# Turning a norm's scale and shift into rows by VectorE blocks, and applying them on GpSimd

## What was changed

VectorE turns `next_norm` (now 128x32, of which eight columns are used) in blocks of 32x32, so that each block of 32 tokens stands along the free dimension; four transfers of eight runs of 128 bytes store it. The row in memory and its load are as before. GpSimd, after its addition to the output, waits for the row and the transposed input and does both passes; VectorE waits for them ahead of the mix. In the tile ahead of the loop, the statistics of the next tile stand some instructions earlier.

```diff
-        next_norm = sb("next_norm", [P, 2, NB])
+        next_norm = sb("next_norm", [P, BLOCK])          # BLOCK = 32
+        next_rows = sb("next_rows", [P, BLOCK])
...
-                sp.wait_ge(pool_rstd.sem, pool_rstd.at(t - 1, 1))
+                sp.wait_ge(dve_rows.sem, dve_rows.at(t))
                 stand_alone(sp, spare, t)
-                st_norm.add(sp.dma_start(norm_rows.rearrange("a (k b p) -> p (a k) b", k=2, p=P), next_norm[:], allow_slow_non_contiguous=True))
+                for k in range(P // BLOCK):
+                    st_norm.add(sp.dma_start(norm_rows.rearrange("a (j k q) -> (a j) k q", j=2 * NB, q=BLOCK)[:, k, :],
+                                             next_rows[k * BLOCK:k * BLOCK + 2 * NB, :]))
...
-            def scale_x(t):
-                dve.wait_ge(ld_xT.sem, ld_xT.at(t))
-                dve.wait_ge(ld_norm.sem, ld_norm.at(t))
+            def next_to_rows(t):
+                dve.wait_ge(pool_rstd.sem, pool_rstd.at(t, 1))
+                dve_rows.add(dve.transpose(next_rows[:], next_norm[:]))
+            def carry_on(t):
                 link(WHOLE, dve.tensor_copy(seq[:, :, :, 0:1], carry_x[:]))
-                link(WHOLE, dve.tensor_tensor(now, by_seq(mix_r[:]), row_scale, ALU.mult))
-            def shift_x(t):
-                settle(WHOLE, t)
-                link(WHOLE, dve.tensor_tensor(now, now, row_shift, ALU.add))
+                dve.wait_ge(pool_x.sem, pool_x.at(t))
                 settle(WHOLE, t)
                 link(WHOLE, dve.tensor_copy(carry_x[:], seq[:, :, :, SEG:SEG + 1]))
...
                 t1(i, 0)
-                scale_x(t)
                 prod(i, 2)
...
                 prod(i, 4)
-                shift_x(t)
                 prod(i, 5)
                 lo01(i, 1)
                 t23(i, 0)
                 prod(i, 6)
+                carry_on(t)
                 mix_difference(WHOLE, t)
...
                 finish(i, 1, 1)
+                next_to_rows(t)
                 rest_x2(WHOLE, t)
...
+            def normal_x(t):
+                pool.wait_ge(ld_xT.sem, ld_xT.at(t))
+                pool.wait_ge(ld_norm.sem, ld_norm.at(t))
+                stand_alone(pool, spare, t)
+                pool_x.add(pool.tensor_tensor(now, by_seq(mix_r[:]), row_scale, ALU.mult))
+                pool.wait_ge(pool_x.sem, pool_x.at(t, 1))
+                pool_x.add(pool.tensor_tensor(now, now, row_shift, ALU.add))
...
             with pool.Fori(1, NT - 1) as i:
+                normal_x(i + 1)
                 tile_deviation(i + 1, 2)
                 next_deviation(i + 1)
                 add_out(i)
```

More of the change, by code:

```diff
@@ L146, in build @@
     X_AFTER = 19
-    DVE_EXTRA = 4
+    DVE_EXTRA = 6
+    BLOCK = 32
     assert vectors.shape[1] == 5 * DC + 4 * HC and w_ffn.shape[1] == 2 * W12 + 2 * HH + W3
@@ L343, in build @@
         WHOLE = Mixing(ctx, nc, DC, range(n_seq), HALVES, SEG, [BANK[b] for b in (6, 7, 6, 7)], by_block(norm[:]),
-                       Chain(ctx, nc, "dve_chain", 38), Chain(ctx, nc, "pool_chain", 2), ahead=1, seqs_ahead=0, like=FIRST[0])
+                       Chain(ctx, nc, "dve_chain", 36), Chain(ctx, nc, "pool_chain", 2), ahead=1, seqs_ahead=0, like=FIRST[0])
         pe_a, pe_b, pe_half, pe_w3 = (tally(n, k) for n, k in (("pe_a", HC), ("pe_b", HC), ("pe_half", HALF_STEPS), ("pe_w3", 2)))
@@ L367, in build @@
         ld_xT = tally("ld_xT", 1, 16, ahead=-2)
-        st_norm = tally("st_norm", 1, 16, ahead=-2)
+        st_norm = tally("st_norm", P // BLOCK, 16, ahead=-2)
+        dve_rows = tally("dve_rows", 1, 1, ahead=-2)
         ld_norm = tally("ld_norm", 1, 16, ahead=-2)
+        pool_x = tally("pool_x", 2, 1, ahead=-2)
         st_out = tally("st_out", n_seq, 16, ahead=0)
@@ L1970, in _ @@
             lo_plain(T1, dve_loG12, 7)
+            next_statistics(1)
             set_flag(3)
@@ L1973, in _ @@
             finish(0, 1, 0)
+            next_to_rows(1)
             rest_x2(WHOLE, 1)
-            next_statistics(1)
             finish(0, 2, 1)
@@ L2108, in next_deviation @@
             def next_deviation(t):
-                deviation(WHOLE, t, dve_var.sem, dve_var.at(t, 2), pool_rstd.add, (next_var, next_mean), (next_norm[:, 0, :], next_norm[:, 1, :]))
+                deviation(WHOLE, t, dve_var.sem, dve_var.at(t, 2), pool_rstd.add, (next_var, next_mean), (next_norm[:, 0:NB], next_norm[:, NB:2 * NB]))
+            def normal_x(t):
[5 more added lines that the diff above has]
+                pool_x.add(pool.tensor_tensor(now, now, row_shift, ALU.add))
             def hi_plain(l, row, s):
@@ L2139, in _ @@
             pool.memset(carry_q[:], 0.0)
+            pool.memset(next_norm[:], 0.0)
             pool.memset(x_late[:, :, 0:1], 0.0).then_inc(late_x, 1)
```

## The program it belongs to

```python
x_prev = jnp.pad(x[:, :-1, :], ((0, 0), (1, 0), (0, 0)))   # x is the layer norm of the input here
xk = x * time_mix_k + x_prev * (1.0 - time_mix_k)          # the same for xv and xr
k = jnp.einsum('btd,ed->bte', xk, W_k)                     # the same for v and r
wkv = _wkv_scan(k, v, time_decay, time_first)
x = x_in + jnp.einsum('btd,ed->bte', r * wkv, W_o)
...
h = silu(_tlin(x, w1_w, w1_s)) * _tlin(x, w2_w, w2_s)      # x is the layer norm of the sum here
h = gelu(_tlin(h, h1_w, h1_s))
h = gelu(_tlin(h, h2_w, h2_s))
return x_sum + _tlin(h, w3_w, w3_s)
```

## Baseline

| | before |
|---|---|
| median of 3 runs | 1563.61 us (1560.7 to 1564.35) |
| profiled execution: time, span | 1560.13 us, 1558.4 us |
| mean granted TensorE clock | 0.979 |
| TensorE matmul busy | 1489.7 us (96%) |
| VectorE busy | 1135.4 us (73%) |
| ScalarE busy | 998.8 us (64%) |
| GpSimd busy | 99.6 us (6%) |
| store of the row, share of the chain that ended last | 10% |
| load of the row, share of that chain | 4% |

### Profiler output for the unedited kernel

The page is one execution under the profiler, slowest core; times in us unless marked ns, Lnnn a source line. Parts: engine busy times, 40 slices in busy tenths (PEclk is TensorE's granted clock), DMA queues, the critical chain, the costliest instruction groups (busy, mean ns, idle before and its releaser), DMA issues.

```text
span 1558.4 us, 27977 instructions
## 1 busy us (share of the span) xinstructions
PE 1489.7 (96%) x10236; PEld 1330.0 (85%) x10236; DVE 1135.4 (73%) x1585; ACT 998.8 (64%) x1525; POOL 99.6 (6%) x127
## 2 busy tenths in 40 slices
PE   8997999999999999998999989999999998989998
PEld 7987897988979789797897978979798897978998
DVE  6784877768787686876858778587776877768655
ACT  7884664757647576575765747567476664757655
POOL 1111000010100101001010010100001010010100
PEclk9999999999999999999999999999999999999999
DMA  9978474765737568375673756747566473755653
GB/s 352 385 284 212 163 254 84 241 149 177 244 101 249 117 202 224 114 254 109 208 207 135 244 118 203 202 146 242 110 219 171 164 253 86 248 137 188 197 171 134
DMA packets 119038, 300.02 MB, mean 193 GB/s; under 512 B 24160, under 2 KB 55520, under 8 KB 117216
## 3 DMA queue, kind: packets, MB, share of 16 engines
q1 hardware_dynamic: 110848, 291.75, 55.7%
q0 software_dynamic: 8160, 7.87, 7.5%
HBM read 265.44 MB, written 33.09 MB: 192 GB/s over the span
## 4 chain that ended last, share of the span: by engine, by line
PE 72%; DMA 14%; DVE 6%; issue 3%; ACT 3%; POOL 1%; DVEq 0%; SPq 0%; POOLq 0%; ACTq 0%
PE acc L710 24%; PE acc L708 24%; PE att L601 10%; DMA norm_rows<-next_norm 10%; DMA norm<-norm_rows 4%; PE att L640 3%; PE acc L682 3%; DVE blocks L1692 2%; PE acc L683 2%; PE acc L837 2%; PE acc L839 2%; ACT blocks L1146 1%; DVE stats L1474 1%; ACT op_hi L1106 1%; POOL next_norm L2097 1%
## 5 line engine op out<-in xcount | busy, mean ns | idle before, releaser
L708 PE MATMUL acc<-op_hi,ring 128*128 128x256 f32 x3360 | 811.5, 286 | 0.5 <-issue 0.5
L710 PE MATMUL acc<-op_lo,ring 128*128 128x256 f32 x3360 | 789.4, 279 | 0.0
L708 PEld LDWEIGHTS acc<-op_hi,ring 128*128 128x128 f32 x3360 | 632.3, 188 | 19.0 <-issue 17.6
L710 PEld LDWEIGHTS acc<-op_lo,ring 128*128 128x128 f32 x3360 | 633.6, 189 | 11.3 <-issue 10.0
L1706 DVE TENSOR_TENSOR op_lo<-blocks,op_hi 128x1024 fp32r<-128x1024 f32 (+2 forms) x271 | 339.7, 1269 | 79.5 <-ACT op_hi L1106 72.7
L1106 ACT ACTIVATE op_hi<-blocks 128x1024 fp32r<-128x1024 f32 (+2 forms) x263 | 284.5, 1093 | 141.3 <-DVE blocks L1701 83.9
L682 PE MATMUL acc<-x_hi,w_rnd 128*128 128x512 f32 x420 | 183.0, 436 | 58.5 <-DVE blocks L1692 58.5
L683 PE MATMUL acc<-x_lo,w_rnd 128*128 128x512 f32 x420 | 179.5, 427 | 0.0
L682 PEld LDWEIGHTS acc<-x_hi,w_rnd 128*128 128x128 f32 x420 | 85.6, 204 | 92.3 <-DVE blocks L1692 73.1
L1102 ACT ACTIVATE fresh<-acc,vec 128x512 f32<-128x512 f32 x105 | 71.3, 683 | 122.7 <-DVE blocks L1692 70.8
L1146 ACT ACTIVATE blocks<-acc,vec 128x256 f32<-128x256 f32 x268 | 104.9, 476 | 68.1 <-PE acc L710 60.8
(11 more groups left out here) (214 smaller groups left out, 1900.7 us busy)
## 6 DMA issues: line engine op xcount, KB each, us to landing
ring<-scratch SPq DMA_DIRECT2D x426, 512.0 KB, 4.2
scratch<-stage SPq DMA_DIRECT2D x11, 1024.0 KB, 12.2
stage<-in_w_ffn SPq DMA_DIRECT2D x10, 1024.0 KB, 10.6
x_in<-in_x SPq DMA_DIRECT2D x32, 256.0 KB, 4.6
out<-x_next SPq DMA_DIRECT2D x30, 256.0 KB, 4.6
out<-mix_v POOLq DMA_DIRECT2D x30, 256.0 KB, 8.9
mix_r<-in_x_T SPq DMA_DIRECT2D x14, 512.0 KB, 10.0
norm<-norm_rows SPq DMA_DIRECT2D x14, 512.0 KB, 3.8
```

The source lines that it names most:

```text
L708: pe.matmul(out, act(w), act(op_hi[:, k, c, :]), start=(begins and c == 0 and m % 2 == 0), stop=False, skip_group_check=True)
L710: mm = pe.matmul(out, act(w), act(op_lo[:, k, c, :]), start=False, stop=(c == QC - 1), skip_group_check=True)
```

## On the chip

Change in run time: -5.8%.

The changed kernel takes 1472.61 us (median of 4 runs, 1470.77 to 1474.81) against 1563.63 us: 91 us less, a ratio of 0.9422 with a 95% interval of 0.9403 to 0.944. The profiled execution has a span of 1470.2 us and a mean granted clock of 0.999, against 1558.4 us and 0.979.

What follows compares the result with a forecast made beforehand. TensorE was taken to bound the kernel (96% busy), losing most in each loop tile's gate stage; 46.5 us of wait plus 23.5 us of clock made 70 us saved, or 1494 us, range 1478 to 1522.

Steps and rivals of the forecast that it cites:

- All of that wait should go, whatever the transfer takes, as long as GpSimd ends before the mix needs it.: Gate stage of loop tiles: taking the row out of VectorE's order among the first seven products saves 46.5 us of wait.
- the sharing: GpSimd's passes beside VectorE's work: if sharing slows GpSimd by half, VectorE waits a few us at the mix.
- the first layer's steps give the mix several us: At the mix: if VectorE waits a few us there for GpSimd, the first layer's steps still keep TensorE fed.
- some 2 us a tile could come back as a wait for the projections, 1522 us: Behind the mix: with GpSimd slowed, part of the gain returns as TensorE's wait for the projections, giving 1522 us.
- The last tile, which has no row to wait for, waits 0.8 us.: Model for loop tiles after the change: 0.8 us of product wait stays in each, so 58.5 - 0.8 - 14 x 0.8 = 46.5 us saved.
- Clock: 14 x 12 x 0.14 = 23.5 us.: After the gate stage's wait: clock 0.86 over 12 us against 1.00 in the last tile; recovering it saves 23.5 us.
- GpSimd in time: Ahead of the mix: two GpSimd passes take 4.7 us, row about 624, GpSimd ends at 629, VectorE at mix about 632.

## Review

### Why the prediction was wrong, although its direction was right

**The main cause.** TensorE lost its time in the gate stage because the row came after VectorE had asked for it. What brought it back is the store as 32 runs of 128 bytes: with the new store alone, and both passes on VectorE at their old places, the kernel took 1471.8 us, against 1472.6 us for the whole change and 1563.6 us before. The store, which is waited for before the load is issued, then needs 3.06 us instead of 12.25 us in the tiles shown.

**"All of that wait should go, whatever the transfer takes, as long as GpSimd ends before the mix needs it."** As the cause, this step failed. It credited the later place and GpSimd, not the store. GpSimd with the old store took 1514.4 us, and the old kernel with VectorE's passes merely moved behind the seventh product took 1499.5 us; TensorE then waited 32.7 and 24.0 us for ScalarE's copy of the first projection. With GpSimd and the old store, VectorE found GpSimd done in 12 of 14 loop tiles, and the wait came back all the same: GpSimd's passes had slowed VectorE's own operations ahead of the mix, two of them from 1.22 us each to 1.5 to 3.5 and 3.2 us. The prediction had let the sharing slow GpSimd and not VectorE. The eighth product of the gate stage stands behind the mix, and TensorE is held once it starts over about 18 us after the first (in 28 tiles its lateness less TensorE's wait gave 18.0 to 18.3 us); in most tiles of the changed kernel it starts after 17.2 us. That is far tighter than the prediction's reading, that the first layer's steps give the mix several us. The caveat that some 2 us a tile could come back as a wait for the projections, 1522 us, has the size of what GpSimd with the old store then gave, 32.7 / 14 = 2.3 us a tile and 1514.4 us, but by the other cause.

**"The last tile, which has no row to wait for, waits 0.8 us."** This was a misread row, and the error that mattered most to the number. The 0.8 us was read from the stretch from 1400 to 1558 us, which began inside the gate stage of the last loop tile. TensorE's timeline of the kernel before shows whose wait it was:

```profile
1397.43 0.79 PE L682 MATMUL acc<-x_hi,w_rnd 128*128 128x512 f32 x1 [3.28 <-DVE blocks L1692]
...
1401.91 0.50 PE L682 MATMUL acc<-x_hi,w_rnd 128*128 128x512 f32 x1 [0.81 <-DVE blocks L1692]
```

The second wait, at 1401.91 us, is behind the shift pass of a tile that had a row; the last tile, whose first product came at 1480.57 us, waited for no product. So no 0.8 us a tile had to stay: the wait fell by 58.1 us, not 46.5 us.

**"Clock: 14 x 12 x 0.14 = 23.5 us."** This takes 14 tiles, 12 us of each and 0.14 of the clock lost there. The mechanism was right; the size was that of one tile, and too small. Stretches of 20 us around the gate stage of the kernel before, and one between two of them (columns: length, busy time of TensorE, weight load, VectorE, ScalarE and GpSimd, granted clock, share of DMA, GB/s):

```profile
621.00:641.00 20.00, 16.32 (x72) 12.62 (x71) 12.85 (x17) 7.70 (x11) 0.20 (x1) 0.91 0.27 43
641.00:716.00 75.00, 75.00 (x556) 68.36 (x555) 57.66 (x81) 52.62 (x80) 4.82 (x6) 1.00 0.70 219
716.00:736.00 20.00, 16.08 (x63) 12.21 (x62) 13.55 (x18) 8.30 (x11) 0.35 (x1) 0.83 0.26 44
```

The tile read lost 20 x 0.09 = 1.8 us, the next one 20 x 0.17 = 3.4 us. Over the span the same matmuls were busy 28.3 us less in the changed kernel. In the first of these stretches matmuls of 512 columns start 0.43 us apart behind the wait that ends at 632.56 us, at the lower level of 1.2 GHz, and 0.23 us apart from 637.37 us on, at 2.4 GHz again. The Trainium skill, in "TensorE: Matmul & The Clock Gate", Part 1, says that activity releases the throttle and that idle periods bring it back; the trace agrees, 0.83 and 0.91 beside waits and 1.00 between.

With the two sizes put right the sum is 58.1 + 28.3 = 86.4 us instead of 70 us, against 88.2 us between the profiled spans and 91.0 us between the medians.

**GpSimd in time.** This held. Two passes were estimated at 4.7 us and measured 2.43 + 2.56 = 5.0 us; the row was expected about 3.4 us after the first product, and GpSimd could start on it 2.0 us after it. It just was not needed for the gain. Against VectorE's 1.22 us a pass on GpSimd takes twice as long. The Trainium skill, in "GPSIMD Engine Reference", section 3.1, gives 1.96 times for a two-input addition; the rows agree.

**Not tried.** In the changed kernel the statistics of the next tile also stand earlier in the tile ahead of the loop, and no run had this move alone. It bears on the first loop tile, which waited 8.9 us before. There the load of the row was issued 10.4 us after the tile's first product; in two runs with the move and the old store 7.1 and 7.7 us after it; in the changed kernel 0.3 us before it. So about 3 us came with the move and 7.5 to 8 us with the store.

### What to carry to other kernels

Before work is moved to another engine because of a wait, look at what ended the wait: here the other engine got only part of the gain and slowed its neighbour where it ran late, while making the transfer's runs contiguous got all of it. When a wait is taken out of one place, work out the next place's deadline in the same clock (here the eighth product, about 18 us after the first), because a late input goes on being late there. And before a stretch without the cost is taken as the model of what remains, check that its edges do not cut into the work of its neighbour.

### What the runs showed of the hardware

In the kernel before, a store of 4 KB as 1,024 single numbers from 128 partitions held the load behind it back for 9.8 to 12.3 us in all 14 tiles; after a turn of 0.20 us on VectorE, four transfers of eight runs did so for 2.6 to 5.5 us, together with their issue. The Trainium skill, "DMA: Bandwidth & Descriptors", Rules for kernel authors, says that a non-contiguous last dimension becomes one descriptor per element; the profile agrees, with 24,160 packets under 512 bytes before and 10,496 after. The transfers beside it also landed sooner with the new store, the addition to the output in 4.3 instead of 8.9 us, though no wait of TensorE in the runs with the old store was put down to it.

GpSimd's passes slow some of VectorE's. One group of VectorE operations, by form, in the kernel after (count, busy us and mean ns, idle us before):

```profile
L1700 DVE TENSOR_TENSOR blocks<-blocks 128x512 f32<-128x512 f32 x30 | 39.8, 1326 | 0.5
```

The same group in the kernel with the new store alone:

```profile
L1707 DVE TENSOR_TENSOR blocks<-blocks 128x512 f32<-128x512 f32 x30 | 20.6, 688 | 0.5
```

One such operation, begun while GpSimd was at work, took 2.28 us, whereas the products beside it, which read one input from an accumulator, kept their 0.75 us (VectorE in the kernel after; GpSimd's passes ran there from 589.84 to 594.87 us):

```profile
590.52 2.28 DVE L1700 TENSOR_TENSOR blocks<-blocks 128x512 f32<-128x512 f32 x1
...
592.72 0.74 DVE L1696 SCALAR_TENSOR_TENSOR blocks<-att,vec,fresh 128x512 f32<-128x512 f32 x1
```

The Trainium skill, "GPSIMD Engine Reference", section 8, says that GpSimd contends with VectorE instructions that have two inputs in SBUF (the cores' on-chip memory outside the accumulators); the rows agree. In this group alone that is 39.8 - 20.6 = 19.2 us of VectorE's time given back of the 34.1 us that the two passes had taken from it; in all VectorE is busy 1132.5 us, against 1137.2 us with both passes on it. In the changed kernel TensorE, at 99%, did not depend on it. With GpSimd doing the passes under the old store it did: two slowed operations ahead of the mix are what held TensorE up in 12 of 14 loop tiles.
